# Rests of two experts in one slot: the last slot of each octet holds two halves of 64 rows, from a list of its own

## The diff under test

The last slot of an octet (all but that of the first) now holds two halves of 64 rows, each with its own expert's weights, for which there is a ninth weight buffer. Up to 16 experts whose last tile has at most 64 rows leave that tile out of the list of single tiles; their last 64 rows come from a second list, in the table's fourth row. In a pair slot the up products are of 64 columns, with each half's weights; the relus write into a buffer that is zero outside of each half's rows, so that four down products add up to both halves' answers in one PSUM tile, which one scatter takes out. The second early octet's last tile is computed in the same way, as two halves of one expert. The diff is cut to its core.

```diff
@@ -45,6 +45,10 @@
 QUAD = 4
 SLOTS = 8
 SP_SLOTS = 4
+PAIR = SLOTS - 1
+HALF = P // 2
+HALVES = 16
+OFTEN = 1024
...
-        w_sb = in_ring(SLOTS * WCOLS, "p (s c) -> p s c", s=SLOTS)
+        w_sb = in_ring((SLOTS + 1) * WCOLS, "p (s c) -> p s c", s=SLOTS + 1)
...
         def load_rows(eng, start, s):
             eng.dma_start(xin[:, s], rows[bass.ds(start, P), :]).then_inc(tile_in[s], 16)
+
+        def load_pair(eng, starts):
+            for half, start in enumerate(starts):
+                eng.dma_start(w_sb[:, PAIR + half], w_pack[bass.ds(start // EXPERT_ROWS, 1)].rearrange("a p c -> (a p) c")).then_inc(tile_in[PAIR], 16)
+                eng.dma_start(xin[half * HALF:(half + 1) * HALF, PAIR], rows[bass.ds(start, HALF), :]).then_inc(tile_in[PAIR], 16)
 
         def load_tile(eng, start, s):
             load_weights(eng, start, s)
@@ -417,6 +456,9 @@
             for distance, step in steps:
                 n = s + distance
                 step(turn + n // SLOTS, n % SLOTS)
...
+
+        def is_pair(turn, s):
+            return s == PAIR and not (isinstance(turn, int) and turn == 0)
...
                 next_tile(starts[s], 0, s)
+            last = load_starts(SP, early_table, EARLY - 1, 1)[0]
+            next_pair([last, last + HALF], 0)
...
                     with sp.If(turn * 2 + 3 < quads):
-                        for s in range(QUAD, SP_SLOTS):
-                            next_tile(starts[s], turn, s)
+                        next_pair(load_starts(SP, table, turn * 2 - 2, 2, row=3), turn)
...
+            pool.iota(part_i[:], [[0, 1]], base=0, channel_multiplier=1)
+            pool.iota(parity_i[:], [[1, 2]], base=1, channel_multiplier=1)
+            place = half_place[:].rearrange("p (o s) -> p o s", s=SLOTS)
+            pool.memset(half_place[:], 0.0)
+            pool.memset(h_pair[:], 0.0)
+            own.after(pool.memset(half_rows[:], 1.0))
+            own.after(pool.memset(place[:, :, PAIR:SLOTS], 1.0))
+            own.after(pool.affine_select(out=place[:, :, PAIR], in_=place[:, :, PAIR], compare_op=ALU.is_ge, fill=0.0, base=0,
+                                         pattern=[[-2, P // SLOTS]], channel_multiplier=1))
+            pool.affine_select(out=place[:, :, PAIR], in_=place[:, :, PAIR], compare_op=ALU.is_ge, fill=0.0, base=1,
+                               pattern=[[2, P // SLOTS]], channel_multiplier=-1)
...
-            starts = load_starts(ACTIVATION, early_table, SLOTS + SP_SLOTS, SLOTS - SP_SLOTS)
+            def spread_bias(turn, s):
+                if s == PAIR - 2:
+                    act.wait_ge(x_turned, turn * SLOTS + (PAIR + 1 + BUFS))
+                    nc.scalar.copy(bias_pair[:], w_sb[:, PAIR:PAIR + 2, B2_COL:B2_COL + 1].to_broadcast([P, 2, HALF])).then_inc(bias_spread, 1)
+
+            starts = load_starts(ACTIVATION, early_table, SLOTS + SP_SLOTS, PAIR - SP_SLOTS)
             for s in range(SLOTS):
                 if s + 3 < SLOTS:
                     copy_early_xt(s + 3)
                 copy_y(0, s)
-                if s >= SP_SLOTS:
+                if SP_SLOTS <= s < PAIR:
                     load_tile(act, starts[s - SP_SLOTS], s)
             act.wait_ge(table_ready, 1)
...
-                        if s >= SP_SLOTS:
+                        spread_bias(turn, s)
+                        if SP_SLOTS <= s < PAIR:
                             load_tile(act, starts[s - SP_SLOTS], s)
...
+            v.tensor_scalar(eighth_i[:], part_i[:], 3, None, ALU.logical_shift_right)
+            v.tensor_scalar(in_eight_i[:], part_i[:], SLOTS - 1, None, ALU.bitwise_and)
+            own.after(v.tensor_scalar(parity_i[:], parity_i[:], 1, None, ALU.bitwise_and))
+            v.tensor_copy(parity[:], parity_i[:])
+            v.tensor_copy(number[:, 1:2], iota_part[:])
+            v.tensor_copy(far[:], in_eight_i[:])
+            own.after(v.tensor_copy(number[:, 0:1], eighth_i[:]))
+            v.tensor_scalar(half_bias[:], parity[:, 1:2], float(HALF), float(-HALF - 1), ALU.mult, ALU.add)
+            v.tensor_tensor(half_rows[:], half_rows[:], parity[:].to_broadcast([P, 2, HALF]), ALU.mult)
+            v.tensor_tensor(number[:, 0:1], iota_part[:], number[:, 0:1], ALU.subtract)
+            own.after(v.tensor_scalar(far[:], far[:], float(PAIR), float(OFTEN), ALU.is_equal, ALU.mult))
+            own.after(v.tensor_tensor(number[:, 0:1], number[:, 0:1], far[:], ALU.add))
+            v.tensor_scalar(single_next[:], number[:, 0:1], 1.0, None, ALU.add)
             for k in FIRST_SPLITS:
                 low_part(0, k)
...
                 dve.wait_ge(total_done, 1)
                 v.tensor_scalar(spare[:], last_ps[:, 0:E], float(-P), None, ALU.add)
                 own.after(v.tensor_scalar(cnt_i[:], last_ps[:, 0:E], -1.0, None, ALU.add))
+                v.tensor_scalar(rem_i[:], cnt_i[:], P - 1, None, ALU.bitwise_and)
                 own.after(v.tensor_scalar(tiles_i[:], cnt_i[:], 7, None, ALU.logical_shift_right))
+                v.tensor_copy(rem[:], rem_i[:])
                 own.after(v.tensor_copy(tiles_f[:], tiles_i[:]))
+                v.tensor_scalar(small[:], rem[:], float(HALF), None, ALU.is_lt)
                 own.after(v.tensor_tensor(tiles_f[:], tiles_f[:], handled[:], ALU.subtract))
...
-            total = upto[:, E - 1:E]
-
             def list_totals():
-                own.after(v.tensor_tensor_scan(upto[:], tiles_f[:], ones_f[:, 0:E], 0.0, ALU.add, ALU.mult))
-                v.tensor_scalar(past[:], upto[:], iota_part[:], None, ALU.is_le)
-                v.scalar_tensor_tensor(out=lw[:], in0=upto[:], scalar=iota_part[:], in1=upto[:], op0=ALU.is_le, op1=ALU.mult)
-                v.tensor_tensor(in_use, iota_part[:], total, ALU.is_lt)
-                own.after(v.tensor_scalar(q_i[:, 0:1], total, float(EARLY + QUAD - 1), None, ALU.add))
+                v.tensor_tensor_scan(upto_small[:], small[:], ones_f[:, 0:E], 0.0, ALU.add, ALU.mult)
+                own.after(v.tensor_tensor_scan(upto_all[:], tiles_f[:], ones_f[:, 0:E], 0.0, ALU.add, ALU.mult))
+                own.after(v.tensor_scalar(upto2[:, 1, :], upto_small[:], float(HALVES), None, ALU.min))
+                own.after(v.tensor_tensor(upto2[:, 0, :], upto_all[:], upto2[:, 1, :], ALU.subtract))
+                v.tensor_tensor(past2[:], upto2[:], number[:].to_broadcast([P, 2, E]), ALU.is_le)
+                v.scalar_tensor_tensor(out=lw[:], in0=upto2[:, 0, :], scalar=number[:, 0:1], in1=upto2[:, 0, :], op0=ALU.is_le, op1=ALU.mult)
+                v.tensor_tensor(in_use2[:], number[:], upto2[:, :, E - 1], ALU.is_lt)
+                v.tensor_scalar(slots_i[:, 0:1], upto2[:, 0, E - 1:E], -1.0, 147.0, ALU.add, ALU.mult)
+                own.after(v.tensor_scalar(slots_i[:, 1:2], upto2[:, 1, E - 1:E], 1.0, float(SLOTS // 2), ALU.add, ALU.mult))
+                v.tensor_scalar(slots_i[:, 0:1], slots_i[:, 0:1], 10, None, ALU.logical_shift_right)
+                v.tensor_scalar(slots_i[:, 1:2], slots_i[:, 1:2], 2 * P - SLOTS, None, ALU.bitwise_and)
+                own.after(v.tensor_reduce(expert2[:], past2[:], AX_X, ALU.add))
+
+            def list_experts():
+                v.tensor_copy(slots_f[:], slots_i[:, 1:2])
+                v.tensor_reduce(first, lw[:], AX_X, ALU.max)
+                for n, (kind, values) in enumerate(((0, handled), (0, spare), (1, spare), (1, rem))):
+                    last = v.scalar_tensor_tensor(out=own4[:, n, :], in0=iota_e[:], scalar=expert2[:, kind:kind + 1], in1=values[:],
+                                                  op0=ALU.is_equal, op1=ALU.mult)
+                own.after(last)
+                own.after(v.tensor_reduce(picked[:], own4[:], AX_X, ALU.add))
+                own.after(v.scalar_tensor_tensor(out=slots_f[:], in0=slots_i[:, 0:1], scalar=upto2[:, 0, E - 1:E], in1=slots_f[:],
+                                                 op0=ALU.add, op1=ALU.max))
+
+            def list_starts():
+                v.tensor_scalar(lst[:, 2:3], slots_f[:], float(EARLY), None, ALU.add)
+                v.scalar_tensor_tensor(out=half_start[:], in0=expert2[:, 1:2], scalar=float(EXPERT_ROWS), in1=picked[:, 2:3],
+                                       op0=ALU.mult, op1=ALU.add)
+                v.tensor_tensor(again_half[:], half_bias[:], picked[:, 3:4], ALU.subtract)
+                v.tensor_scalar(q_i[:, 0:1], slots_f[:], float(EARLY + QUAD - 1), None, ALU.add)
+                own.after(v.tensor_tensor(base, first, picked[:, 0:1], ALU.subtract))
                 v.tensor_scalar(q_i[:, 1:2], q_i[:, 0:1], 2, None, ALU.logical_shift_right)
-                own.after(v.tensor_reduce(expert, past[:], AX_X, ALU.add))
-
-            def list_experts():
-                v.tensor_reduce(first, lw[:], AX_X, ALU.max)
-                v.scalar_tensor_tensor(out=own_handled[:], in0=iota_e[:], scalar=expert, in1=handled[:], op0=ALU.is_equal, op1=ALU.mult)
```

(108 more changed lines are left out.)

## The computation

```python
def gnn(x, adj, kernel, bias, beta):
    scale = jnp.reciprocal(jnp.sum(adj, axis=1) + beta)
    agg = adj @ x + beta[:, None] * x
    return scale[:, None] * agg @ kernel + bias

def ffn(x, Wr, br, W1, b1, W2, b2):          # 64 experts, top 2, 128 -> 256 -> 128
    topk_logits, topk_idx = jax.lax.top_k(x @ Wr + br, 2)
    gates = jax.nn.softmax(topk_logits, axis=1)
    ...                                       # combine holds the gates by row and expert
    for e in range(64):
        h = jax.nn.relu(x @ W1[e] + b1[e])
        y = h @ W2[e] + b2[e]
        out = out + combine[:, e:e + 1] * y
    return out

x = x + gnn(layernorm(x), adj, ...)
x = x + ffn(layernorm(x), ...)
```

## Where the time went without the edit

| what | value |
|---|---|
| time, median of 3 | 385.62 us |
| time of the profiled execution | 383.72 us |
| its span in the profile | 381.8 us |
| busy PE, DVE, ACT, POOL | 338.2, 299.2, 167.2, 224.1 us |
| moved by DMA | 119.28 MB |
| scatters of answers (POOL, L594) | 90, together 88.5 us |
| masks of a slot's answers (DVE, L982) | 92 |

### One profiled run, no edit

The page is one execution under the profiler, slowest core; times in us unless marked ns, Lnnn a source line. Parts: engine busy times, 40 slices in busy tenths (PEclk is TensorE's granted clock), DMA queues, the critical chain, the costliest instruction groups (busy, mean ns, idle before and its releaser), DMA issues.

```text
span 381.8 us, 8569 instructions
## 1 busy us (share of the span) xinstructions
PE 338.2 (89%) x2076; PEld 280.1 (73%) x2076; DVE 299.2 (78%) x916; ACT 167.2 (44%) x275; POOL 224.1 (59%) x220
## 2 busy tenths in 40 slices
PE   5988899999999999999998997999999999999200
PEld 2335686886876867868868986799999999999200
DVE  3778889989899899899895765966777777777187
ACT  2566595574864854756633212212121221122272
POOL 4360003875857857848576573767777777777400
PEclk9999999999999999999999999999999999999855
DMA  8999896995995987969959968889999999996197
GB/s 303 364 426 407 337 368 231 357 415 229 415 407 233 419 339 299 420 234 402 409 235 394 377 212 249 227 248 318 289 298 303 290 302 280 293 295 182 38 387 263
DMA packets 45561, 119.28 MB, mean 312 GB/s; under 512 B 7641, under 2 KB 19566, under 8 KB 37346
## 3 DMA queue, kind: packets, MB, share of 16 engines
q1 hardware_dynamic: 29090, 97.21, 68.2%
q10 hardware_dynamic: 11520, 13.26, 11.6%
q0 software_dynamic: 4928, 8.54, 6.1%
HBM read 104.02 MB, written 16.65 MB: 316 GB/s over the span
## 4 chain that ended last, share of the span: by engine, by line
DVE 39%; PE 35%; DMA 11%; ACT 8%; issue 4%; SPq 2%; POOL 1%; POOLq 0%; ACTq 0%; DVEq 0%
DVE adj_low L792 20%; PE bank L1206 8%; PE bank L1087 6%; DMA adj_ring<-adj_t 6%; PE bank_pair L1220 5%; PE bank L1220 4%; DMA expert_answers<-adj_ring,ans 4%; ACT adj_high L652 3%; ACT payload L667 3%; PE bank L1200 2%; PE bank_pair L1217 2%; PE bank L1217 2%; DVE x_sb L1025 2%; DVE x_sb L803 2%; DVE adj_ring L828 2%
## 5 line engine op out<-in xcount | busy, mean ns | idle before, releaser
L792 DVE TENSOR_TENSOR adj_low<-adj_ring,adj_high 128x2048 fp32r<-128x2048 f32 x47 | 106.8, 2285 | 12.4 <-ACT adj_high L652 12.3
L589 POOL DMA_INDIRECT dispatched_rows<-payload,slot x64 | 93.5, 1460 | 31.5 <-issue 17.2
L652 ACT CAST adj_high<-adj_ring 128x2048 fp32r<-128x2048 f32 x47 | 89.5, 1906 | 45.1 <-DMA adj_ring<-adj_t 23.6
L594 POOL DMA_INDIRECT expert_answers<-adj_ring,ans x90 | 88.5, 983 | 30.3 <-issue 16.8
L1101 PE MATMUL bank<-adj_high,z_hi 128*128 128x512 f32 (+1 forms) x200 | 79.4, 401 | 0.8 <-ACT adj_high L652 0.8
L1102 PE MATMUL bank<-adj_high,z_lo 128*128 128x512 f32 (+1 forms) x200 | 74.7, 377 | 0.0
L1087 PE MATMUL bank<-adj_ring,z_sb 128*128 128x128 f32 (+2 forms) x240 | 63.5, 414 | 5.3 <-DVE z_sb L778 3.6
L987 DVE TENSOR_SCALAR adj_ring<-bank,adj_ring 128x128 f32<-128x128 f32 x184 | 56.0, 346 | 8.9 <-PE bank L1206 5.8
L1206 PE MATMUL bank<-xt_sb,adj_ring 128*128 128x128 f32 x368 | 56.2, 275 | 0.2 <-ACT xt_sb L679 0.2
L1087 PEld LDWEIGHTS bank<-adj_ring,z_sb 128*128 128x128 f32 x240 | 35.7, 191 | 26.1 <-issue 21.6
L1105 PE MATMUL bank<-adj_low,z_hi 128*128 128x512 f32 (+1 forms) x200 | 50.7, 378 | 0.2 <-DVE adj_low L792 0.2
(11 more groups left out here) (157 smaller groups left out, 419.9 us busy)
## 6 DMA issues: line engine op xcount, KB each, us to landing
adj_ring<-adj_t SPq DMA_DIRECT2D x64, 1024.0 KB, 8.7
adj_ring<-w_pack SPq DMA_DIRECT2D x52, 257.5 KB
adj_ring<-w_pack ACTq DMA_DIRECT2D x40, 257.5 KB
dispatched_rows<-pad_rows SPq DMA_DIRECT2D x8, 528.0 KB, 14.8
adj_ring<-expert_answers SPq DMA_DIRECT2D x8, 512.0 KB, 6.6
adj_ring<-dispatched_rows SPq DMA_DIRECT2D x52, 66.0 KB
adj_ring<-dispatched_rows ACTq DMA_DIRECT2D x40, 66.0 KB
out<-x_sb SPq DMA_DIRECT2D x8, 256.0 KB, 4.2
```

Of the source, the lines that this page charges most:

```text
L589: pool.indirect_dma_start(rows, bass.IndirectOffsetOnAxis(ap=slot[:, b, t, k:k + 1], axis=0), payload[:, b, t, k, :], None).then_inc(scatt ...
L594: pool.indirect_dma_start(y_tok, bass.IndirectOffsetOnAxis(ap=ans[:, s:s + 1], axis=0), y_sb[:, s, :], None, bounds_check=N * K - 1, oob_i ...
L652: nc.scalar.copy(high[:, m % PARTS], adj_sb[:, slot_of(g, k)]).then_inc(hi_ready, 1)
L792: v.tensor_tensor(low[:, m % PARTS], adj_sb[:, slot_of(g, k)], high[:, m % PARTS].bitcast(F32), ALU.subtract).then_inc(lo_ready, 1)
```

## On the chip

The kernel now needs 11.3% more time.

The changed kernel takes 430.52 us (median of 4; 427.11 to 433.69) against 385.97 us before; the ratio is 1.1125, with a 95% interval of 1.1022 to 1.1228. That is 44.6 us more, where about 5 less was forecast. Times are medians of all executions; a ratio compares only those in the chip's faster state, with executions of the kernel before that were taken alongside (medians 385.89 us for the first two experiments, 384.83 for the last two), so it can differ a little from the quotient of two medians.

A forecast was written before the change was run, and what follows sets the result against it. GpSimd's scatters were taken to set the expert stage's pace, with TensorE close behind and the limit after the change. 9.8 - 6 + 3 - 2 made about 5 us gained: 380.8 us, between 376.5 and 385.5.

The forecast's parts named there:

- That GpSimd set the pace before: Expert stage: GpSimd's scatters, 1.29 us apart, set the pace with TensorE close behind; eight fewer save GpSimd 10.3 us.
- how many tiles go: Expert stage: 16 small rests become 8 pairs, so scatters fall from 90 to 82 and computed slots from 92 to 84.
- The sum: Whole kernel: 9.8 - 6 + 3 - 2 us, about 5 us gained.
- The rival named: Expert loop: if transfers, at 0.96 of their time, bind, 2 us gained, 3 to 4 lost, 387 us; no separate chance given.
- The pairs' cost for TensorE, 6 us: Nine pair slots: two more down products and half-width up products with twice the weight loads cost 4 to 8 us.
- The list, 1 to 2 us: Ahead of the expert loop: the list's longer chain, some eleven vector instructions of about 0.2 us, costs perhaps 1 to 2 us.
- The constants, 1 us: New constants stand ahead of vector work that feeds the products and cost perhaps 1 us.
- The 3 us of scatters at the end: End of the expert stage: GpSimd's scatter backlog of roughly 3 us goes, counted as gain.

The follow-up runs named there:

- the first two experiments: Changed kernel with the pair's transfers issued by ScalarE, 406.47 us; kernel before the change with slot 7's single tile loaded by SyncE, 401.65 us.
- the last two: Second half's weights cut to 8 of 515 columns: in the changed kernel with the pair's load on ScalarE, 394.32 us; in the changed kernel itself, 426.68 us.

## Looking back

### Why the prediction was wrong

It forecast 380.8 us, and the kernel took 430.5. The main cause is where the pair's load stands: on SyncE's queue, behind a wait for slot 7 and ahead of the next loads of slots 0 to 3. With that load moved to ScalarE and nothing else changed the kernel took 406.5 us, 24 us less; with only slot 7's old single tile moved to SyncE the kernel of before took 401.7 us, 15.8 us more. Both moves also changed the engine's DMA queue that carries the transfers, but the loads that TensorE waited for landed after much the same time on either (4.55 to 5.88 us but for one on SyncE's in the change, 4.66 to 5.55 us on ScalarE's). Of the 44.6 us lost, some 12 more went when most of the pair's second weights were left out besides; the rest is taken apart at the end of this section.

- **That GpSimd set the pace before: half right; how many tiles go: right.** GpSimd's scatters 1.29 us apart make 10.3 us for eight, and an octet took 9.8 to 10.8 us. But TensorE was busy for 106.24 of the last 107.53 us of its expert work, and GpSimd waited 12.0 us for answers between 250 and 355 us: the two were about level. Scatters fell from 90 to 82 and computed slots from 92 to 84, as counted.
- **The sum (9.8 us of TensorE's work saved on eight tiles, less 6 for pairs, plus 3 for scatters at the end, less 2 for list and constants): this step failed.** It priced work on the engines, took it for granted that each tile is there when TensorE wants it, and so put waiting for loads at nothing. A tile is asked for when its slot is free and is wanted five tiles, 6.1 us, later; in one octet of the changed kernel the rows of slot 1, issued at 341.21, took 4.57 us to land. There SyncE asked for slot 0's tile 3.5 us late, after 2.5 us of issuing for the pair and 2.2 us of loop and register loads. TensorE waited 26.5 us for rows in the whole stage. By the Trainium skill (DMA: Bandwidth & Descriptors, "Anatomy of one DMA — SWDGE (gpsimd) path") a semaphore wait is served by the issuing sequencer, before the DMA engines see the transfer; the trace agrees, since slot 0's load stood behind the pair's wait. The Trainium skill (DMA: Bandwidth & Descriptors, "Issuing engines are not separate DMA queues") also says that a second issuing engine saves only the time to initiate a transfer, usually small against the transfer. Here the measurement decides otherwise: ScalarE as the issuer was worth 24 us.
- **The clock had no term in it.** Behind a wait of 2.09 us TensorE ran at 0.50 of its speed, 1.2 GHz, for over 4 us; the stage's mean was 0.85, and its records took 20 us longer than at the old speed. The clock fell so behind the last wait of each of nine octets (0.61 to 2.59 us) and stayed at 0.98 or more behind the other waits (0.76 to 1.50 us). With the pair's load on ScalarE it stayed at 1.00 behind waits of 2.37 and 2.16 us and fell behind one of 2.35 us; what decides is not shown by the length of a wait alone. The Trainium skill (TensorE: Matmul & The Clock Gate, "HAM oscillation — how this bites in real kernels") tells of a kernel in which every round's wait for a load sends the next round off at the low clock; the trace of the changed kernel agrees, with 0.50 behind the last wait of every octet, and that with the pair on ScalarE does not, as some octets kept 1.00.
- **The rival named, transfers busy for 0.96 of the time: the wrong resource.** It took the load's throughput as what might bind. Their share fell to 0.68 (the bytes only from 119.28 to 119.01 MB, not by the 2% assumed); what bound was when each load was asked for, and how long a single one took to land. The bytes of a pair do count, but by lateness: with the order mended, leaving out most of the second half's weights took 12 us off (406.5 to 394.3), and with the order as in the change at most a few (426.7 for 430.5, intervals overlapping).
- **The pairs' cost for TensorE, 6 us: nearly right.** Measured 0.83 us each, 7.5 for nine. **The list, 1 to 2 us: too small.** From slot 0's to slot 7's down products the first octet took 17.1 us (235.08 to 252.20) for 12.6 before (235.19 to 247.82), 4.5 more, with part of it at the low clock (0.50 from 246 to 252.2); in the run with most of the second weights left out, where the clock stayed at 1.00, it was 2.7 more. The sum also took 2 us for list and constants, where its terms make 2 to 3 us and its rival was given 3 to 4. **The constants, 1 us: not settled.** Slot 0's down products come at the same time in the change as before, and 2.45 us later (237.64) in the run with most of the second weights left out, in one trace each.
- **The 3 us of scatters at the end: they went, and the gain did not come.** In the change SyncE starts to fetch the answers (SPq is SyncE issuing transfers) 2.7 us after the last matmul ends at 401.32, where it took 5.8 us before (after 355.35). But ScalarE reaches the gates' exponential, for which it loads a table, only when it is through with its loop, whose unused turns it steps through at about 1.06 us each. From its last copy that takes 6.84 us in the change (in brackets: idle time before); before it took 5.64 us, and ScalarE then still stood 2.06 us for the answers. So the weighting of the answers starts 9.66 us after the last matmul in the change and 9.53 us before. Before, then in the change:

```profile
361.14 1.29 SPq L517 DMA_DIRECT2D adj_ring<-expert_answers  x3
361.30 1.28 ACT L748 ACT_TABLE_LOAD   x1 [5.64 <-issue]
364.88 1.28 ACT L753 ACTIVATE adj_ring<-adj_ring,gates 128x128 f32<-128x128 f32 x4 [2.06 <-DMA adj_ring<-expert_answers]
```

```profile
404.04 2.25 SPq L564 DMA_DIRECT2D adj_ring<-expert_answers  x5
408.44 1.28 ACT L813 ACT_TABLE_LOAD   x1 [6.84 <-issue]
410.98 1.28 ACT L818 ACTIVATE adj_ring<-adj_ring,gates 128x128 f32<-128x128 f32 x4 [1.01 <-DVEq L1066]
```

So even with every load in time the change could hardly gain: 9.8 us of tiles less 7.5 for pairs and 2.7 to 4.5 for the list is 0.4 to 2.2 us lost, and nothing came back at the end. With the order mended and most of the second weights left out the kernel still took 394.3 us, 2.4% more than before. The two traces show where that lies (spans of 391.6 and 381.8 us): 2.45 us ahead of slot 0's first down products, with an open cause; 7.3 us from there to the last matmul, in which TensorE's busy time fell by 1.35 us (117.21 to 115.86) and its idle time rose by 8.65 us (2.95 to 11.6), 5.5 of them waits for rows; and nothing behind the last matmul, 26.5 us in both. A pair with its full weights loaded in time was not tried.

### What to carry to other kernels

Before a load is moved or added, look for the engine that issues it and at what stands behind it in that engine's program: a wait in front of one load holds back all later ones, and the loop's own end (here 2.2 us) comes on top. In a loop whose slots are refilled just in time, compare the lead (tiles from a slot's release to its next use x time of one tile) with issue plus landing before counting instructions saved. When a change takes turns out of a loop of fixed length, look at what stands behind that loop on each engine: turns that do nothing still cost time. Merging two half-filled tiles saves the scatter and the slot, but neither the second weights nor their products.

### What was not expected of the hardware

An up product with 64 columns costs nearly as much as one with 128: eight records took 0.84 us (0.105 us each) against 0.45 us for four (0.112 us each), each with its own load of 128 columns of weights. Four register loads from a table, with the ends of a branch and a loop, cost SyncE 2.2 us between two issues. A loop turn in which ScalarE has nothing to do cost about 1.06 us. A transfer of 33 KB of rows took SyncE 0.49 us to issue, and one of 66 KB 0.33 us.
